# First expert tile issued directly behind the attention loop; gate mixes and output projections moved into the expert tiles

## The edit

Batches 0 to 2: `difference`, `mix` and `project` go into steps 0 to 2 of the expert loop, one batch in each (batch 0 just ahead of step 0 on VectorE and TensorE, its `add_projection` in step 0). Batch 3: its whole gate, mix and projection stand behind the last tile; on TensorE `gate_hidden(3)` comes between the last `second_layer` and the last `rotated`. `first_layer(0)` stands behind the last `values`, ahead of `outputs_transposed(3)` and `project(0)`; on ScalarE `outputs_transposed(3)` moves into step 0. The steps of the other Gelu branch (`gelu_steps`) start one expert step later. On GpSimd three of the four `base` additions move among the scatters. The mix buffers lie in other memory, so that row tiles 4 to 7 are loaded only after three mixes are made. The core of the diff:

```diff
 @ SP
-            for t in range(XRING):
+            for t in range(XRING // 2):
                 rows_in(t)
             for u in range(NTILE):
                 if u + 2 < NTILE:
                     weights(u + 2)
+                if u == 1:
+                    sp.wait_ge(s["mixed"], NB - 1)
+                    for t in range(XRING // 2, XRING):
+                        rows_in(t)
 @ POOL
             for t in range(NTILE):
                 expert_rows_out(t, 0)
                 expert_rows_out(t, 1)
-            for b in range(NB):
-                base(b)
+                if t in (5, 8, 11):
+                    base((t - 5) // 3)
+            base(NB - 1)
 @ PE (old stage behind the loop removed)
-            for b in range(NB - 1):
-                gate(b, 2 + b)
-            values(NB - 1, NPAIR - 1)
-            te.wait_ge(s["lin_free"], LIN_STEPS * NB)
-            outputs_transposed(NB - 1)
-            te.wait_ge(s["pv_taken"], NPAIR * NB)
-            project(0, 6)
-            te.wait_ge(s["oT_done"], NB)
-            x_turned(0)
-            te.wait_ge(s["ex_done"], EXPM_STEPS)
-            gate_hidden(NB - 1, 1)
-            te.wait_ge(s["negmaxT_done"], NHALF)
-            project(1, 7)
-            gate(NB - 1, 0)
-            te.wait_ge(s["gate_done"], 3)
-            project(2, 4)
-            te.wait_ge(s["gate_done"], NB)
+            gate(0, 4)
+            te.wait_ge(s["lin_free"], LIN_STEPS * NB)
+            x_turned(0)
+            te.wait_ge(s["negmaxT_done"], NHALF)
+            gate(1, 7)
+            gate(2, 3)
+            values(NB - 1, NPAIR - 1)
+            te.wait_ge(s["ex_done"], EXPM_STEPS)
+            first_layer(0)
+            te.wait_ge(s["gate_done"], 2)
+            outputs_transposed(NB - 1, 7)
+            te.wait_ge(s["pv_taken"], NPAIR * NB)
+            project(0, 6)
             for u in range(NTILE + 2):
                 if u + 1 < NTILE:
                     x_turned(u + 1)
-                if u < NTILE:
+                if 1 <= u < NTILE:
                     first_layer(u)
-                if u == 0:
-                    te.wait_ge(s["proj_added"], 1)
-                    project(NB - 1, 6)
+                if u in (1, 2):
+                    te.wait_ge(s["proj_added"], u)
+                    project(u, 6)
 ...
+                if u == NTILE:
+                    te.wait_ge(s["hidl_done"], 2 * NTILE)
+                    gate_hidden(NB - 1, 0)
+            gate(NB - 1, 1)
+            project(NB - 1, 2)
 @ ACT
-            for b in range(NB - 1):
-                sigmoid(b, 2 + b)
-            outputs_transposed(NB - 1)
 ...
-            x_affine(0)
-            gate_relu(NB - 1, 1)
-            second_high(0)
-            sigmoid(NB - 1, 0)
+            second_high(0)
+            x_affine(0)
+            sigmoid(0, 4)
+            sigmoid(1, 7)
+            sigmoid(2, 3)
             for u in range(NTILE):
 ...
+                if u == 0:
+                    outputs_transposed(NB - 1, 7)
 ...
+            gate_relu(NB - 1, 0)
+            sigmoid(NB - 1, 1)
 @ DVE
+            first_high(0)
+            x_split(0)
             take_values(NB * NPAIR - 1)
             normalise(NB - 1)
+            second_low(0)
             difference(0)
             mix(0)
-            difference(1)
-            mix(1)
-            difference(2)
-            mix(2)
-            difference(3)
-            first_high(0)
-            add_projection(0, 6)
-            x_split(0)
-            add_projection(1, 7)
-            second_low(0)
 ...
-            mix(3)
-            add_projection(2, 4)
             for u in range(NTILE + 2):
                 if u + 1 < NTILE:
                     x_split(u + 1)
                     first_high(u + 1)
-                if u == 0:
-                    add_projection(3, 6)
+                if u == 2:
+                    add_projection(2, 6)
 ...
                 if u + 1 < NTILE:
                     second_low(u + 1)
+                if u < 2:
+                    difference(u + 1)
+                    mix(u + 1)
+                    add_projection(u, 6)
 ...
+            difference(NB - 1)
+            mix(NB - 1)
+            add_projection(NB - 1, 2)
```

More of the change, by code:

```diff
@@ L177, in attention_and_moe_block @@
         hidh = sg("hidh", [P, 2, NC, S], f32r)
[L178 to L181, removed]
         hidl = sg("hidl", [P, 2, NC, S], f32r)
@@ L203, in attention_and_moe_block @@
         xt_i = xt[:, :, :, :].bitcast(i32)
+        late_ring = xt[:, XRING // 2:XRING, :, :].rearrange("p r j c -> p (r j c)")
+        gg = lambda b: late_ring[:, b * S:(b + 1) * S] if b < NB - 1 else ab[:, 0, :]
+        gd = lambda b: room[:, b * S:(b + 1) * S] if b < NB - 1 else ab[:, 1, :]
         back = [back_0, hidl[:, :, :, :].rearrange("p a c n -> p (a c n)")[:, 0:NT * ROW].rearrange("p (t c) -> p t c", c=ROW)]
@@ L650, in base @@
             def base(b):
-                pool.wait_ge(s["proj_added"], NB)
+                pool.wait_ge(s["proj_added"], b + 1)
                 pool.wait_ge(s["gb_done"], 3 * (b + 1))
@@ L788, in values, with outputs_transposed @@
                 last.then_inc(s["pv_ps"], 1)
-            def outputs_transposed(b):
+            def outputs_transposed(b, bank):
                 te.wait_ge(s["o_normed"], b + 1)
                 for i in range(NBLK // 2):
-                    last = nc.tensor.transpose(ps[:, 5, i * P:(i + 1) * P],
+                    last = nc.tensor.transpose(ps[:, bank, i * P:(i + 1) * P],
                                                on[:, 2 * i:2 * i + 2, :].rearrange("p a c -> p (a c)"), ident[:, :])
@@ L951, in _ @@
                         te.wait_ge(s["lin_free"], LIN_STEPS * b + 1)
-                        outputs_transposed(b - 1)
+                        outputs_transposed(b - 1, 5)
                     if b + 2 < NB:
@@ L998, in project @@
                 for t in range(TB):
-                    last = mm(ps[:, bank, t * P:(t + 1) * P], gd[:, b, t * P:(t + 1) * P], wmat(M_WO), start=True, stop=True)
+                    last = mm(ps[:, bank, t * P:(t + 1) * P], gd(b)[:, t * P:(t + 1) * P], wmat(M_WO), start=True, stop=True)
                 last.then_inc(s["proj_ps"], 1)
@@ L1009, in x_turned @@
                 last.then_inc(s["xT_ps"], 1)
-            te.wait_ge(s["p1_done"], 2 * NPAIR * NB)
-            for b in range(NB - 1):
-                gate(b, 2 + b)
-            values(NB - 1, NPAIR - 1)
-            te.wait_ge(s["lin_free"], LIN_STEPS * NB)
-            outputs_transposed(NB - 1)
-            te.wait_ge(s["pv_taken"], NPAIR * NB)
-            project(0, 6)
-            te.wait_ge(s["oT_done"], NB)
-            x_turned(0)
-            te.wait_ge(s["ex_done"], EXPM_STEPS)
-            gate_hidden(NB - 1, 1)
-            te.wait_ge(s["negmaxT_done"], NHALF)
-            project(1, 7)
-            gate(NB - 1, 0)
-            te.wait_ge(s["gate_done"], 3)
-            project(2, 4)
-            te.wait_ge(s["gate_done"], NB)
             def first_layer(u):
@@ L1039, in first_layer @@
                     for ch in (2 * j, 2 * j + 1):
+                        if u == 0 and ch == 3:
+                            te.wait_ge(s["gate_done"], 3)
                         o = ps[:, ch, :]
@@ L1049, in second_layer @@
                 else:
-                    te.wait_ge(s["proj_added"], 3)
+                    te.wait_ge(s["gate_done"], 1)
                 te.wait_ge(s["w2_high"], u + 1)
@@ L1080, in rotated @@
                 if t == 0 and j == 0:
-                    te.wait_ge(s["proj_added"], NB)
+                    te.wait_ge(s["proj_added"], NB - 1)
                 else:
@@ L1087, in rotated @@
                 last.then_inc(s["rot_ps"], 1)
+            te.wait_ge(s["p1_done"], 2 * NPAIR * NB)
+            gate(0, 4)
[11 more added lines that the diff above has]
+            project(0, 6)
             gelu_steps = gelu_branch_steps()
@@ L1105, in _ @@
                     rotated(u - 2, 1)
-                if u < 3 * NB:
-                    if u >= 1:
-                        te.wait_ge(s["gb_done"], u)
+                if 1 <= u <= 3 * NB:
+                    if u >= 2:
+                        te.wait_ge(s["gb_done"], u - 1)
                     else:
-                        te.wait_ge(s["proj_added"], 2)
+                        te.wait_ge(s["oT_done"], NB)
                     next(gelu_steps).then_inc(s["gb_ps"], 1)
+                if u == NTILE:
[3 more added lines that the diff above has]
+            project(NB - 1, 2)
             assert next(gelu_steps, None) is None and next(ex_steps, None) is None
@@ L1265, in key_features, with outputs_transposed @@
                 A(lt[:, 1, :], lt[:, 0, :], ACT.Exp, bias=small[:, 4:5]).then_inc(s["lin_exp"], 1)
-            def outputs_transposed(b):
+            def outputs_transposed(b, bank):
                 act.wait_ge(s["oT_ps"], b + 1)
-                src = ps[:, 5, :].rearrange("p (i a c) -> p i a c", a=2, c=BQ)
```

(48 more changed lines are left out.)

## The program it belongs to

```python
# attention branch, x of 4 x 512 x 128
gate_in = concat([lin_out, win_out, h])                 # linear and window attention
gate = sigmoid(maximum(gate_in @ wg1 + bg1, 0) @ wg2 + bg2)
out = gate * lin_out + (1 - gate) * win_out             # the "mix"
attn = out @ wo + bo + x                                # the "projection" and the residual
# expert branch
abel = gelu(xn @ abel_w + abel_b)
tw, ti = top_k(xn @ gate_w + gate_b, 2)                 # two of eight experts per token
moe = sum over the two of softmax(tw) * (gelu(xn @ w1[e] + b1[e]) @ w2[e] + b2[e])
nonabel = moe @ rot
g = sigmoid(concat([abel, nonabel]) @ mix_w + mix_b)
ffn = x + abel * (1 - g) + nonabel * g
# result: x + attn + ffn
```

## The kernel as it stood

| what | value |
|---|---|
| time, median of 3 runs | 391.36 us (390.42 to 393.14) |
| profiled execution: its own time, and its span | 394.12 us, 392.4 us |
| mean granted TensorE clock | 0.897 |
| busy: PE, DVE, ACT, POOL | 297.6, 293.6, 248.1, 232.5 us |
| attention loop ends (last exponential) | about 232 us |
| first Gelu of expert tile 0 | 250.84 us |
| last scatter issued | 368.30 us |

### Profiler output for the unedited kernel

How to read it: one execution, slowest core, us unless ns; L and a number is a source line. 1 busy time by engine, 2 the same in 40 slices (tenths; PEclk the granted TensorE clock), 3 DMA queues, 4 the chain that set the end, 5 groups by cost and what they waited for, 6 DMA issues and landing times.

```text
span 392.4 us, 6911 instructions
## 1 busy us (share of the span) xinstructions
PE 297.6 (76%) x2343; PEld 236.2 (60%) x2343; DVE 293.6 (75%) x597; ACT 248.1 (63%) x394; POOL 232.5 (59%) x258
## 2 busy tenths in 40 slices
PE   1283759987787669898679996999999999997000
PEld 0152437786565556776567864778888888885000
DVE  3896973599379996979673549989898889884057
ACT  3188356596579664876643683898788888882000
POOL 7007766398667996778887760005455455557850
PEclk9996868899899696999896998999999999999655
DMA  8949456493500056101041034124445454311273
GB/s 173 189 121 231 97 147 151 106 156 100 150 0 8 3 165 183 55 29 34 27 119 63 23 105 119 54 55 134 134 130 170 124 141 142 95 35 48 64 192 107
DMA packets 46098, 40.99 MB, mean 104 GB/s; under 512 B 6000, under 2 KB 39265, under 8 KB 46064
## 3 DMA queue, kind: packets, MB, share of 16 engines
q1 hardware_dynamic: 35198, 30.51, 30.7%
q10 hardware_dynamic: 7922, 3.97, 5.6%
q0 software_dynamic: 2944, 6.08, 4.6%
HBM read 18.12 MB, written 12.14 MB: 77 GB/s over the span
## 4 chain that ended last, share of the span: by engine, by line
PE 48%; DVE 26%; issue 8%; SPq 5%; DMA 5%; POOL 4%; ACT 3%; DVEq 0%; POOLq 0%; ACTq 0%
DVE nm L1607 4%; POOL expert_rows L647 3%; PE ps L738 3%; PE ps L1060 3%; PE ps L1061 3%; PE ps L1059 3%; PE ps L1042 3%; PE ps L1044 3%; PE ps L1043 3%; SPq L290 2%; PE ps L741 2%; PE ps L1086 2%; DVE ot L1684 2%; PE ps L762 2%; PE ps L865 2%
## 5 line engine op out<-in xcount | busy, mean ns | idle before, releaser
L647 POOL DMA_INDIRECT expert_rows<-yo,xt x60 | 58.5, 975 | 76.4 <-DVE yo L1871 65.4
L609 POOL TENSOR_TENSOR p<-pe,p 128x512 f16<-128x512 f32 x56 | 64.7, 1170 | 17.6 <-ACT pe L1315 8.7
L1607 DVE TENSOR_REDUCE nm<-ps 128x4 f32<-128x512 f32 x64 | 42.4, 686 | 25.8 <-PE ps L741 25.1
L1315 ACT ACTIVATE pe<-ps,small 128x512 f32<-128x512 f32 x64 | 44.2, 691 | 22.3 <-PE ps L767 20.2
L1315 ACT ACTIVATE p<-ps,small 128x512 f16<-128x512 f32 x64 | 44.3, 692 | 0.0
L1890 DVE TENSOR_TENSOR hidl<-ps,hidh 128x1024 fp32r<-128x1024 f32 x30 | 36.5, 1219 | 8.5 <-ACT hidh L1389 8.5
L762 PE MATMUL ps<-idr,bt_r 128*128 128x256 f32 x128 | 36.5, 369 | 5.4 <-DMA q_even<-mvz 3.4
L738 PE MATMUL ps<-bs,identh 128*128 128x512 bf16 x64 | 28.5, 445 | 15.2 <-DMA k<-ks 8.3
L1386 ACT ACTIVATE ps<-ps,bias 128x512 f32<-128x512 f32 x60 | 37.3, 661 | 0.7 <-PE ps L1044 0.5
L589 POOL DMA_INDIRECT slot_rows<-zst,rt_room x32 | 32.2, 1006 | 9.3 <-issue 7.0
L1389 ACT ACTIVATE hidh<-ps 128x1024 fp32r<-128x1024 f32 x30 | 30.8, 1027 | 1.0
(11 more groups left out here) (307 smaller groups left out, 828.7 us busy)
## 6 DMA issues: line engine op xcount, KB each, us to landing
wr<-in_w_cat SPq DMA_DIRECT2D x15, 512.0 KB, 3.8
slot_rows<-lin_t ACTq DMA_DIRECT2D x15, 258.0 KB, 5.4
xt<-slot_rows SPq DMA_DIRECT2D x15, 258.0 KB, 3.3
k<-ks SPq DMA_DIRECT2D x18, 128.0 KB, 2.4
q_even<-qz SPq DMA_DIRECT2D x6, 256.0 KB, 4.3
q_odd<-qz SPq DMA_DIRECT2D x6, 256.0 KB, 5.9
q_even<-qz SPq DMA_DIRECT2D x12, 128.0 KB, 2.4
q_odd<-qz SPq DMA_DIRECT2D x12, 128.0 KB, 2.9
```

Of the source, the lines that this page charges most:

```text
L609: nc.gpsimd.tensor_tensor(p2[:, n % 2, c], pe[:, n % 2, c], p1[:, n % 2, c], ALU.subtract).then_inc(s["p2_done"], 1)
L647: nc.gpsimd.indirect_dma_start(expert_rows, bass.IndirectOffsetOnAxis(ap=xt_i[:, t % XRING, i, P:P + 1], axis=0), yo[:, t % YRING, i, :], ...
L1315: A(buf[:, n % 2, g * 512:(g + 1) * 512].rearrange("p (i a c) -> p i a c", a=2, c=BQ), src, ACT.Exp, bias=small[:, 1:2]).then_inc(s[done], 1)
L1607: V.tensor_reduce(nm[:, h % 2, 4 * g:4 * g + 4, i4], ps[:, g, :].rearrange("p (i c) -> p i c", c=P), AX.X, ALU.max, negate=True).then_inc( ...
```

## A guess before measuring

VectorE and queue order bound the kernel between the loops; inside the expert loop TensorE is full, VectorE nearly so in early steps. Terms: -5.3 + 5.4 + 0.7 = +0.8, so 392.2 us, range 387.5 to 395.5.

## Measured

Run time went up by 1.2%.

| | before | after |
|---|---|---|
| time, median | 392.12 us (4 runs, 390.42 to 393.14) | 397.01 us (4 runs, 393.76 to 398.31) |
| ratio to before, 95% interval | | 1.0124 (1.0066 to 1.0182) |
| profiled execution: time, span | 394.12, 392.4 us | 396.07, 394.2 us |

What follows compares the result with a forecast made beforehand.

Steps and rivals of the forecast that it cites:

- The first Gelu comes 5.3 us earlier: Between attention loop and expert loop: first Gelu moves from 250.84 us to about 245.5, some 5.3 us earlier.
- VectorE's new operations in the early steps: Steps 0 to 2: batches 1 and 2 add 5.4 us on VectorE; fourth tile's first layer 0.1 us late.
- The hidden gate ahead of the last rotation: At the end: last rotation shifts about 1.6 us, GpSimd absorbs about 0.9, so the scatter comes 0.7 us later.
- Batch 3 out of the way: Expert loop: moving batch 3's mix away offsets later starts of the other Gelu branch; no separate size given.
- The alternative named in the prediction: Steps 0 to 2: new operations fit VectorE's waits, 5.3 us stay, time 386.8 us; faster by over 1%: 0.22.

## Afterwards

### Why the prediction was wrong

The forecast was no change, 392.2 us in a range of 387.5 to 395.5. Measured were 397.0 us, against 392.1 before.

**Main cause.** In the third expert step (step 2) TensorE waits 1.65 us, and then runs at half rate, because the projection of batch 2 and the first rotation (that of tile 0) share a PSUM bank. The rotation may not start until VectorE has added the projection, and VectorE first splits the next tile. With this projection alone moved to another bank the third step's end comes 4.0 us earlier and the kernel takes 391.74 us, ratio to before 1.002 (0.9966 to 1.0073): no loss is left. That edit also removes 0.40 us of wait ahead of the projection, and its trace had the last tile at full rate, worth another 1.6 us; but with the gate of batch 3 moved behind the last rotation as well, the third step again ended 4.0 us earlier, the last tile ran at half rate, and the kernel took 392.71 us (0.9982 to 1.007). Filling the same wait with unused matmuls, which keeps the wait but not the idleness, brings 1.5 of the 4.0 us back. The Trainium skill, "PSUM — Partial Sum Buffer", section "PSUM bank collisions raise a hardware error", asks that PSUM be guarded by bank rather than by address; the wait in the code is such a guard, and the trace shows its price here, 1.65 us of idle TensorE. Whether putting the addition ahead of the splits in VectorE's queue would do as well was not tried.

Point by point; times are counted from the end of the attention loop:

1. *The first Gelu comes 5.3 us earlier.* Right: 5.8 us (13.18 us against 18.97).
2. *VectorE's new operations in the early steps, eight of 0.68 us ahead of the splits for the next first layer, give 5.4 us of it back, and the fourth tile's first layer starts 0.1 us late.* This is the step that failed: 8.3 us were given back, and the fourth tile started 2.5 us late (39.60 against 37.07). The path was wrong, not only the size. No first layer of the third or fourth tile waits for a split. What the rows show instead:
   - VectorE's operations for batch 1 hold TensorE back by 1.8 us ahead of projection 1. With TensorE kept busy so that tile 1's first layer ran at full rate, tile 2 still started no earlier (27.23 against 27.25 us), so this is VectorE and not the clock. Those for batch 2 cost nothing once the bank is free: there projection 2 starts without a wait.
   - The passes of projections 1 and 2 take 0.9 and 1.0 us of TensorE. The prediction put them at nothing, though it called TensorE full.
   - The later step of the other Gelu branch adds 0.5 us in step 1.
   - The wait behind projection 2, of the rotation for the bank, and the half-rate passes after it cost 4.0 us. The prediction had TensorE wait only ahead of the projections, and priced every pass at full rate.

   Without the bank wait 4.3 us are given back (the fourth tile starts at 35.60 us against 37.07). That this lies near the forecast 5.4 is luck: only 1.8 of it is VectorE.
3. *The hidden gate ahead of the last rotation delays the first scatter of the last tile by 0.7 us.* Right: counted from the end of the last second layer that scatter comes 0.8 us later (3.76 us against 2.99). The last scatter comes 1.0 us later (7.77 against 6.78); with the gate behind the rotation it came at 6.31.
4. *Batch 3 out of the way offsets the later start of the other Gelu branch.* Not so: from the fourth to the last tile's first layer the changed kernel takes 80.35 us against 79.92. TensorE is full there, and the branch step that is one tile late adds 0.4 us.
5. *Not foreseen:* in both traces of the changed kernel the last second layer ran partly at half rate, 1.6 us, and in the one trace before it did not. It also came and went between kernels with the same work up to there, so how much of it belongs to the change is open.

In the traces the terms are 2.5 (early steps) + 0.4 (other branch) + 1.6 (last second layer) + 1.0 (gate) + 0.5 (read-back to the end) = 6.0 us of the 6.1 found between the attention loop's end and the span's end; the medians say 4.9 (397.01 less 392.12). Where the other 1.2 us went is open: there is one trace of the kernel before. The alternative named in the prediction, that the new operations fit into VectorE's waits and the whole lead stays, fell: even without the bank wait 4.3 of the 5.8 us are given back.

Where the clock falls, the rows show it: idle 1.65 us, then passes of 0.63 us and a mean granted clock of 0.59 over 4 us; with the idle time filled, 0.39 us and 1.00. The passes of 0.63 and 0.39 us are those of the half and the full level, 1.2 and 2.4 GHz. The Trainium skill, "TensorE: Matmul & The Clock Gate", Part 1, says that activity releases the throttle and idleness brings it back; the traces of this wait, idle and filled, agree.

### What to carry to other kernels

When work is moved into a loop that is already full, follow each output buffer to its next writer, not only each operand to its producer: a shared PSUM bank ties a later, unrelated matmul to the place that the bank's reader has in another engine's queue. An idle stretch of TensorE that the chain cannot avoid may cost more than its own length, through the passes behind it; price it with and without the half rate. And where a stage with the same code ends several microseconds apart from run to run, compare two traces from the end of that stage on.

### What the runs showed of the hardware

- TensorE's wait ahead of the first rotation, 1.65 to 1.66 us, was followed by half-rate passes in all four traces that had it (two of the changed kernel, one with the gate of batch 3 moved behind the last rotation, one with extra matmuls in step 0), and not in the trace in which unused matmuls filled it. Its length alone does not decide: with the extra matmuls in step 0, a wait of 1.66 us ahead of projection 1 was followed by full-rate passes.
- The last tile's waits of 1.35 and 0.61 us were followed by half rate in five traces and not in three, with the same order of work on TensorE from there to the end of the last second layer.
- The end of the attention loop varied from 226.9 to 231.9 us over eight traces with the same code, while the stretch from there to the fourth tile repeated within 0.2 us between the two traces of the changed kernel (39.60 and 39.76).
